# Relative attention: scores by whole query and key tiles in five pieces per group, sums turned in four parts

## What was changed

`natural` and `turned` go from six pieces per group to five. Before, the diagonal tiles of two heads were one piece (two masks of 512 columns, eight scores of 128) and the tiles off the diagonal two more kinds (384 columns; 256 and 128 columns). Now a query tile (or key tile, when turned) is scored with all the tiles that it sees in one matmul of 512, 384, 256 or 128 columns, and its mask covers only the diagonal tile of that matmul. `values` takes one matmul per head and key tile where it took two for three of the four tiles. `turn_sums` is issued in four parts between pieces, `values(y, 0)` moves from j = 4 to j = 2, and turning and projecting the output of the last sequence moves from the group p = 0 to p = 1. The load of the next input is issued right after the one before has been read.

```diff
-        TILES = (2, 1, 3, 0)
+        PIECES = 5
+        TILES = (0, 3, 1, 2)
...
-        FAR_AT = {0: 4 * P, 1: 7 * P, 2: 9 * P}
+        KEYS_AT = (0, 5 * P, 8 * P, 4 * P)
...
-            def diagonal(me, mask, left, right, tiles):
-                for a in range(2):
-                    pe.matmul(bank(me, a).rearrange("p (t c) -> p t c", t=TPS), rank["id_bf"][:], bc(mask, 1, TPS),
-                              start=True, stop=False, skip_group_check=True)
-                for n, t in enumerate(tiles):
-                    for a in range(2):
-                        done = score(bank(me, a)[:, P * n:P * (n + 1)], left(a, t, t + 1), right(a, t, t + 1), False)
-                return done
+            def shut(target, mask):
+                pe.matmul(target, rank["id_bf"][:], bc(mask, 1, target.shape[1]) if len(target.shape) == 3 else mask,
+                          start=True, stop=False, skip_group_check=True)
+
+            def score(target, left, right):
+                return pe.matmul(target, left, right, start=False, stop=True, skip_group_check=True)
...
-                if j < 2:
-                    done = diagonal(me, far_mask, q, k, TILES)
-                elif j < 4:
-                    for a in range(2):
-                        done = score(bank(me, a)[:, 0:3 * P], q(a, 3, 4), k(a, 0, 3), True)
-                else:
-                    for at, t in ((0, 2), (2, 1)):
-                        for a in range(2):
-                            done = score(bank(me, a)[:, P * at:P * (at + t)], q(a, t, t + 1), k(a, 0, t), True)
+                q = lambda t: qT[:, g, P * t:P * (t + 1)]
+                k = lambda r, n: kT[:, g, r, 0:P * n]
+                for a in range(2):
+                    b, r = bank(me, a), 2 * (j % 2) + a
+                    if j < 2:
+                        shut(b[:, 3 * P:4 * P], far_mask)
+                        done = score(b[:, 0:4 * P], q(3), k(r, 4))
+                    elif j < 4:
+                        shut(tiles_of(b, 2, 2), far_mask)
+                        score(b[:, 0:3 * P], q(2), k(r, 3))
+                        done = score(b[:, 3 * P:4 * P], q(0), k(r, 1))
+                    else:
+                        shut(every_second(b, 1), far_mask)
+                        for h in range(2):
+                            done = score(b[:, 2 * P * h:2 * P * (h + 1)], q(1), k(2 * a + h, 2))
                 done.then_inc(filled(me), 1)
...
-                pieces = [(kt, kt + 1, P * kt)]
-                if kt < TPS - 1:
-                    pieces.append((kt + 1, TPS, FAR_AT[kt]))
-                for lo, hi, at in pieces:
-                    for r in range(G):
-                        done = pe.matmul(O[32 * r:32 * (r + 1), P * lo:P * hi], va[:, s % 2, kt, G * g + r, :],
-                                         probs[:, r, at:at + P * (hi - lo)],
-                                         start=(kt == 0), stop=(lo == kt), skip_group_check=True)
+                at, n = KEYS_AT[kt], N - P * kt
+                for r in range(G):
+                    done = pe.matmul(O[32 * r:32 * (r + 1), P * kt:N], va[:, s % 2, kt, G * g + r, :], probs[:, r, at:at + n],
+                                     start=(kt == 0), stop=(kt == 2), skip_group_check=True)
...
-                for j in range(6):
+                for j in range(PIECES):
                     if y + 1 < GROUPS:
                         natural(y + 1, j)
+                    if j == 2 and p == 0 and s:
+                        turn_sums(s - 1, 2)
                     turned(y, j)
                     if j == 0 and p == 1 and s + 1 < B:
                         turn_input(s + 1)
                     if j == 1 and p == 0 and s:
-                        turn_sums(s - 1)
+                        turn_sums(s - 1, 0)
+                        turn_sums(s - 1, 1)
+                    if j == 2:
+                        if p == 0 and s:
+                            turn_sums(s - 1, 3)
+                        values(y, 0)
                     if j == 2 and y + 3 < GROUPS:
                         project(y + 3, 0)
-                    if j == 3 and p == 0 and s:
+                    if j == 2 and p == 1 and s:
                         turn_output(s - 1)
-                    if j == 4:
-                        values(y, 0)
-                    if j == 5 and p == 0 and s:
+                    if j == 4 and p == 1 and s:
                         project_output(s - 1)
...
                 values(y, 1)
                 if y + 1 < GROUPS:
                     turn_maxima(y + 1)
+                values(y, 3)
                 values(y, 2)
-                values(y, 3)
```

More of the change, by code:

```diff
@@ L252, in relative_attention @@
         sm = sb("a_sm", [P, TPS, H])
-        maxima = sb("a_maxima", [P, 2, G, TPS, 4])
-        top = sb("a_top", [P, G, TPS])
+        maxima = sb("a_maxima", [P, 2, G, 7])
         neg = sb("a_neg", [P, TPS, G, 32], F32R)
@@ L407, in _ @@
         def _(sp):
+            sp.dma_start(xa[:], normed[:, 0, :, :]).then_inc(xa_in, 16)
             for s in range(B):
-                if s:
-                    wait_m_filled(sp, ("x", s - 1))
-                sp.dma_start(xa[:], normed[:, s, :, :]).then_inc(xa_in, 16)
+                if s + 1 < B:
+                    wait_m_filled(sp, ("x", s))
+                    sp.dma_start(xa[:], normed[:, s + 1, :, :]).then_inc(xa_in, 16)
                 if s:
@@ L424, in join_queries @@
                 if y >= NG:
-                    wait_used(pool, ("turn", y - NG, 5))
+                    wait_used(pool, ("turn", y - NG, PIECES - 1))
                 pool.tensor_tensor(qT[:, y % NG, :], high[:, 0, :].bitcast(F32), lowT[:, 0, :], ALU.add).then_inc(joined, 1)
@@ L478, in _ @@
             keep_state(0)
-            pool.wait_ge(filled_in, 3 + G)
+            pool.wait_ge(filled_in, 2 + G)
             join_queries(0)
@@ L525, in near_terms, with tiles_of, every_second @@
                           start=True, stop=True).then_inc(filled(me), 1)
-            def score(target, left, right, start):
-                return pe.matmul(target, left, right, start=start, stop=True, skip_group_check=True)
-            def diagonal(me, mask, left, right, tiles):
-                for a in range(2):
-                    pe.matmul(bank(me, a).rearrange("p (t c) -> p t c", t=TPS), rank["id_bf"][:], bc(mask, 1, TPS),
-                              start=True, stop=False, skip_group_check=True)
-                for n, t in enumerate(tiles):
-                    for a in range(2):
-                        done = score(bank(me, a)[:, P * n:P * (n + 1)], left(a, t, t + 1), right(a, t, t + 1), False)
-                return done
+            def shut(target, mask):
[3 more added lines that the diff above has]
+                return pe.matmul(target, left, right, start=False, stop=True, skip_group_check=True)
+            def tiles_of(b, at, n):
+                return b[:, P * at:P * (at + n)].rearrange("p (t c) -> p t c", t=n)
+            def every_second(b, at):
+                return b.rearrange("p (h t c) -> p h t c", h=2, t=2)[:, :, at, :]
             def natural(y, j):
@@ L544, in natural @@
                 wait_slot(pe, me)
-                q = lambda a, t, n: qT[:, g, P * t:P * n]
-                k = lambda a, t, n: kT[:, g, 2 * (j % 2) + a, P * t:P * n]
-                if j < 2:
-                    done = diagonal(me, far_mask, q, k, TILES)
-                elif j < 4:
-                    for a in range(2):
-                        done = score(bank(me, a)[:, 0:3 * P], q(a, 3, 4), k(a, 0, 3), True)
-                else:
-                    for at, t in ((0, 2), (2, 1)):
-                        for a in range(2):
-                            done = score(bank(me, a)[:, P * at:P * (at + t)], q(a, t, t + 1), k(a, 0, t), True)
+                q = lambda t: qT[:, g, P * t:P * (t + 1)]
[13 more added lines that the diff above has]
+                            done = score(b[:, 2 * P * h:2 * P * (h + 1)], q(1), k(2 * a + h, 2))
                 done.then_inc(filled(me), 1)
@@ L563, in turned @@
                 wait_slot(pe, me)
[L564 to L574, removed]
+                k = lambda r, t: kT[:, g, r, P * t:P * (t + 1)]
+                q = lambda t: qm[:, y % 2, P * t:N]
+                for a in range(2):
+                    b, r = bank(me, a), 2 * (j % 2) + a
+                    if j < 2:
+                        shut(b[:, 0:P], far_mask_t)
+                        done = score(b[:, 0:4 * P], k(r, 0), q(0))
+                    elif j < 4:
+                        shut(tiles_of(b, 0, 2), far_mask_t)
+                        score(b[:, 0:P], k(r, 3), q(3))
+                        done = score(b[:, P:4 * P], k(r, 1), q(1))
+                    else:
+                        shut(every_second(b, 0), far_mask_t)
+                        for h in range(2):
+                            done = score(b[:, 2 * P * h:2 * P * (h + 1)], k(2 * a + h, 2), q(2))
```

(61 more changed lines are left out.)

## The computation

```python
scores = jnp.einsum('bhqd,bhkd->bhqk', Qh, Kh)
idx = _rel_index(S, S)              # clip(k - q, -2, 2) + 2
rel_k = rel_k_table[idx]
scores = (scores + jnp.einsum('bhqd,qkd->bhqk', Qh, rel_k)) / scale
causal = jnp.tril(jnp.ones((S, S), dtype=bool))
scores = jnp.where(causal[None, None], scores, jnp.asarray(-1000000000.0, scores.dtype))
attn = jax.nn.softmax(scores, axis=-1)
out = jnp.einsum('bhqk,bhkd->bhqd', attn, Vh)
rel_v = rel_v_table[idx]
out = out + jnp.einsum('bhqk,qkd->bhqd', attn, rel_v)
out = out.transpose(0, 2, 1, 3).reshape(B, S, E)
return out @ W_o + b_o
```

## Where the time went without the edit

| | |
|---|---|
| time, median of three | 4173.66 us (4173.25 to 4183.75) |
| profiled execution: its time, its span | 4166.46 us, 4164.5 us |
| TensorE matmul busy, whole span | 3801.8 us (91%) |
| VectorE, ScalarE, GpSimd busy, whole span | 3277.2, 2190.6, 2546.6 us |
| 295 to 360 us, 65 us inside the relative attention: TensorE, VectorE, ScalarE, GpSimd busy | 62.30, 36.43, 30.25, 28.83 us |
| granted TensorE clock there | 0.97 of full speed |

### One profiled run, no edit

The page is one execution under the profiler, slowest core; times in us unless marked ns, Lnnn a source line. Parts: engine busy times, 40 slices in busy tenths (PEclk is TensorE's granted clock), DMA queues, the critical chain, the costliest instruction groups (busy, mean ns, idle before and its releaser), DMA issues.

```text
span 4164.5 us, 168735 instructions
## 1 busy us (share of the span) xinstructions
PE 3801.8 (91%) x68864; PEld 2994.7 (72%) x68864; DVE 3277.2 (79%) x7032; ACT 2190.6 (53%) x3918; POOL 2546.6 (61%) x2998
## 2 busy tenths in 40 slices
PE   3999996999988999889999889998899998899998
PEld 2666674888866888657878667887578786678876
DVE  4555554999968999678989688997699896789976
ACT  1544443666535666435656356665366564466652
POOL 3444533787716788527778257875188782478770
PEclk9999997999999999999999999999899999999999
DMA  2000001222202222202222112221022221122210
GB/s 46 6 6 11 6 9 48 60 57 57 61 27 54 57 60 61 56 22 57 59 60 60 31 46 57 62 60 54 18 62 60 60 60 39 38 57 59 63 49 21
DMA packets 155115, 191.48 MB, mean 46 GB/s; under 512 B 56390, under 2 KB 77892, under 8 KB 153540
## 3 DMA queue, kind: packets, MB, share of 16 engines
q1 hardware_dynamic: 154308, 180.27, 17.0%
HBM read 22.61 MB, written 2.10 MB: 6 GB/s over the span
## 4 chain that ended last, share of the span: by engine, by line
PE 75%; DVE 5%; issue 3%; ACT 1%; POOL 0%; DVEq 0%; DMA 0%; SPq 0%; ACTq 0%; POOLq 0%
PE PS L1213 18%; PE PS L1199 9%; PE PS L1333 9%; PE PS L1201 8%; PE PS L1237 8%; PE PS L1200 8%; PE PS L1223 7%; PE PS L1383 3%; PE PS L1327 2%; PE PS L1361 1%; PE PS L1349 1%; PE PS L1354 1%; DVE ss L1610 1%; DVE t L1603 1%; DVE m L1615 1%
## 5 line engine op out<-in xcount | busy, mean ns | idle before, releaser
L1151 POOL TENSOR_TENSOR t<-t 128x1024 f32<-128x1024 f32 x384 | 909.1, 2374 | 324.8 <-DVE t L1605 324.4
L1435 ACT ACTIVATE va<-PS 128x512 f32<-128x512 f32 x384 | 230.1, 599 | 983.2 <-PE PS L1201 983.1
L1156 POOL TENSOR_TENSOR t<-t,rn 128x1024 f32<-128x1024 f32 x384 | 723.8, 1907 | 31.1 <-POOL rn L145 31.1
L1199 PE MATMUL PS<-w_hi,xh 128*128 128x512 f32 x1152 | 519.5, 451 | 74.9 <-DVE xl L1047 63.2
L1603 DVE TENSOR_TENSOR t<-PS,rope 128x512 f32<-128x512 f32 x768 | 521.2, 679 | 25.5 <-ACT sq L1466 24.7
L1466 ACT ACTIVATE sq<-PS 128x512 f32<-128x512 f32 x768 | 455.5, 594 | 33.8 <-PE PS L1201 13.6
L1213 PE MATMUL PS<-constants,t 128*128 128x128 f32 x3072 | 449.4, 280 | 22.0 <-POOL t L1156 22.0
L1201 PE MATMUL PS<-w_lo,xh 128*128 128x512 f32 x1152 | 465.7, 404 | 0.0
L1200 PE MATMUL PS<-w_hi,xl 128*128 128x512 f32 x1152 | 464.6, 403 | 0.0
L1610 DVE TENSOR_REDUCE ss<-sq 128x16 f32<-128x1024 f32 x384 | 447.9, 1206 | 0.0
L1213 PEld LDWEIGHTS PS<-constants,t 128*128 128x128 f32 x3072 | 357.7, 143 | 69.6 <-POOL t L1156 25.8
(11 more groups left out here) (171 smaller groups left out, 8128.1 us busy)
## 6 DMA issues: line engine op xcount, KB each, us to landing
vs<-va SPq DMA_DIRECT2D x768, 130.0 KB
vs<-va SPq DMA_DIRECT2D x768, 65.0 KB
t<-in_L_ffn_Wqkv SPq DMA_DIRECT2D x6, 1536.0 KB, 6.6
w_out<-in_L_ffn_Wo SPq DMA_DIRECT2D x6, 512.0 KB, 7.5
a_normed<-in_L_attn_x SPq DMA_DIRECT2D x8, 256.0 KB, 4.7
a_xa<-a_normed SPq DMA_DIRECT2D x8, 256.0 KB, 3.3
a_xo<-in_L_attn_x SPq DMA_DIRECT2D x8, 256.0 KB, 3.0
out<-total SPq DMA_DIRECT2D x8, 256.0 KB, 3.5
```

The source lines that it names most:

```text
L1151: pool.tensor_tensor(mine[:, i, :], mine[:, i, :], t2[:, i, :], ALU.add).then_inc(done, 1)
L1156: pool.tensor_tensor(h, h, bc(rn[:, H * i:H * (i + 1)], 2, HB), ALU.mult).then_inc(done, 1)
L1199: pe.matmul(out, hi, w_hi, start=True, stop=False)
```

## Timing with the edit

New time over old: 0.9833, so faster.

The changed kernel takes 4107.38 us (median of four runs, 4096.48 to 4113.51) against 4173.73 for the kernel before: a ratio of 0.9833, with a 95% interval of 0.9807 to 0.9858, so about 70 us less.

What follows compares the result with a forecast made beforehand. The prediction took TensorE as the limit in relative attention. Its terms, 18 + 9 + 14 = 41 us, came off 4173.66 us to give 4132 us, range 4106 to 4158.

Steps and rivals of the forecast that it cites:

- the stage: The first stage, relative attention, some 550 us of the 4173.66, where the change was to act; the later stage untouched.
- the price of one matmul: TensorE in relative attention: 0.048 us per matmul, on top of 0.40 ns per column.
- all three terms: Relative attention: fewer score and mask matmuls 18 us, fewer value matmuls 9 us, better balance of the queue 14 us.
- I had 14: TensorE's queue in relative attention: more even pieces remove a third of about 41 us of stalls, 14 us.
- the two largest waits: TensorE's stalls on the maxima, 20.0 us, and the projection's split, 11.6 us, in 420 us; about 41 over the stage.
- I had 18: Scores and masks in relative attention: twelve fewer matmuls save 0.58 us per group, 18 us over 32 groups.
- I had 9: Values in relative attention: 28 to 16 matmuls per group, twelve fewer at half the price, 9 us.
- The way to the other side: Relative attention: scores each waiting 0.16 us for their mask to drain, 3.2 us per group, kernel about 4235 us.

## Review

### Why the prediction was wrong

The direction, the stage and the price of one matmul were right; the sizes of all three terms were not, and their errors cancel in part. I had forecast 41 us less, 4132 us; by the measured ratio the kernel takes about 4104 us, just below the range of 4106 to 4158 (the median of its own runs, 4107.38, stands at that edge). The relative attention lost 75 us, from 609.0 to 534.0; the forecast had counted it as some 550 us long.

- **Main cause: the five even pieces, 42 us; I had 14.** TensorE's queue alternates pieces that VectorE reads with pieces that ScalarE reads. A pair of old 384-column pieces asked TensorE for some 0.8 us against a VectorE reduction of 0.95, a pair of diagonal pieces for 2.6 against 1.23, so the queue stalled at the short ones. A new pair takes 1.43 to 1.54 us against 1.22. With the score matmuls cut back to their old widths but the new pieces kept, the stage took 567.3 us, 41.8 less than the 609.0 before; the new order of the work on the old pieces alone took 606.1, only 3.0 less. So the pieces, with the order and the merged values that came with them, carry 39 to 42 us.

  The failed step is the sentence that counted "a third" of the two largest waits, 31.6 us over 420 or 41 over the stage, because the rest would be hidden under running matmuls. In the runs nearly all of the waiting was time. Read from start to start where nothing holds them, the old pieces of a group add up to about 8.7 us, and the new pieces with the old widths to about 8.8 (an estimate from TensorE's timelines): what the queue asks for did not fall. Yet a sequence of four groups at full clock went from 72.60 to 67.31 us. And the waits of the weight loads for a slot, those for no marked cause left out, went from 83 to 37 us over the stage, by the rows of both kernels. Some of them the forecast had not counted at all: 12.7 us for the exponentials and 16.6 for VectorE's reading of V, of which 0.5 was left. Three of the rows before, over the stage (total us, times, longest):

```profile
PEld a_SL L528 <- DVE a_maxima L773: 24.3, 24, 2.0
...
PEld a_SL L516 <- ACT a_probs L702: 10.3, 15, 0.7
...
PEld a_SL L516 <- DVE a_va L759: 9.3, 16, 0.8
```

  The idle time of TensorE's matmuls shows less than half of this. It fell by 18.4 us, from 47.7 to 29.3, and the recorded busy time by 23.4, from 561.3 to 538.0, with the same scores: waits stand inside the busy time as well. One such wait in the kernel before, from the timelines of TensorE and of its weight loads: a turned pair of 384 columns, 0.40 us or less where nothing holds it, passes 0.72 us to the next start. The matmuls' rows mark no wait there, the weight load of the next marks 0.42 us.

```profile
418.03 0.62 PE L528 MATMUL a_SL<-a_qm,a_kT 128*128 128x384 f32 x2
418.75 0.91 PE L523 MATMUL a_SL<-a_w_all,a_xT 128*128 128x384 f32 x2
...
418.75 0.30 PEld L523 LDWEIGHTS a_SL<-a_w_all,a_xT 128*128 128x128 f32 x2 [0.42 <-DVE a_va L759]
```

- **The score widths: 33 us; I had 18.** The price, 0.048 us per matmul, held: 24 narrower score matmuls per group cost 0.048 us each in a sequence at full clock, and 0.052 over the whole stage, in which two groups also ran at a lower clock. The failed step is the count. I took the net number of score and mask matmuls, 64 to 52 per group. But 24 scores went and 12 masks came, and the masks cost next to nothing: with the same scores, twelve masks more brought the pieces of a group from about 8.7 to 8.8 us. The masks' bf16 weights load in 98 ns on record, the scores' float32 ones in 193; that this is the reason was not tried. The Trainium skill, in "TensorE: Matmul & The Clock Gate", section "Weight-path perf modes — Fast Weight Load (FWL) and DoubleRow", says that the fast load of 128 weights is on for types other than FP32; the two durations agree with it.

- **The values: 0 us where TensorE is the limit; I had 9.** With these matmuls of the changed kernel cut in two again, twelve more per group at the same columns, the groups that TensorE fills changed by 0.01 to 0.03 us (16.52, 14.77 and 16.95 us against 16.51, 14.74 and 16.93). The stage did take 8.7 us more in the one execution of that kernel, because the granted clock fell to 0.90 in six fourth groups and to 0.83 in one first group. Whether the cut made it fall is open; if it did, about 9 us came out by luck, and not through the price per matmul.

- **The sums in four parts: not in the forecast at all.** In the kernel before, these parts alone saved 1.0 us. In the changed kernel, putting the sums back in one block of 3.8 us cost 15.6 us, since the granted clock fell to 0.50 behind the block. A first group at a mean clock of 0.91 or 0.92 took 1.7 us more than at full clock in the changed kernel (18.2 against 16.51), but only 0.3 to 0.4 more in the kernel before (20.62 to 20.78 against 20.34), where the queue had waits to hide it in. The parts are what keeps the gain of the pieces, and the 15.6 are not to be added to the 42.

- **The way to the other side did not come.** I feared 0.16 us for each score that has to wait for its mask to drain. A mask and the score on top of it follow each other at 0.04 us in the records, and the pair fits into 0.36 us.

- **What was given back.** In the fourth group of a sequence TensorE got 1.7 us lighter and the group only 0.2 us shorter: more of VectorE's small operations now fall onto GpSimd's. The lines of after, VectorE's timeline and GpSimd's, one operation of the same kind before, and TensorE's three stretches of idle time in that group:

```profile
383.16 2.48 DVE L815 TENSOR_TENSOR a_d<-a_s,a_neg 128x16 f32<-128x16 f32 x2
...
391.20 1.14 DVE L797 TENSOR_SCALAR a_sm<-a_sm 128x64 f32<-128x64 f32 x1
```

```profile
383.08 2.52 POOL L448 TENSOR_TENSOR a_prod<-a_near 128x512 f32<-128x512 f32 x2 [4.69 <-DVE a_va L773]
...
390.96 1.33 POOL L440 TENSOR_TENSOR a_xo<-a_xo,a_bias 128x512 f32<-128x512 f32 x1
```

```profile
434.62 0.20 DVE L784 TENSOR_SCALAR a_sm<-a_sm 128x64 f32<-128x64 f32 x1
```

```profile
386.30 0.23 PE L529 MATMUL a_SL<-mask_bf,id_bf 128*128 128x128 bf16 x1 [0.71 <-DVE a_qm L822]
...
393.53 0.28 PE L529 MATMUL a_SL<-mask_bf,id_bf 128*128 128x256 bf16 x1 [1.29 <-DVE a_maxima L786]
...
398.78 0.44 PE L607 MATMUL a_M<-constants,a_neg 128*128 128x128 f32 x2 [0.47 <-DVE a_neg L809]
```

  The same operation on 64 elements took 0.20 us before and 1.14 now, ending when GpSimd's ends; the pair that made `a_d` takes 2.48 us here, 1.29 at this place before, and 0.28 at 398.76 us with GpSimd idle. The Trainium skill, in "SBUF — State Buffer", section "SBUF: two separate sides", says that VectorE and GpSimd share one port pair under an exclusive lock: an operation of VectorE in a two-port mode or with two inputs from SBUF is blocked for the whole of a GpSimd instruction that came first. The trace agrees for the pair, whose operations have two inputs. Each of TensorE's three waits, 2.47 us in all, ends on VectorE, two directly behind a long operation and one on such an operation itself (`a_neg`, 1.17 us in place of 0.19). That this collision is what holds the fourth group is read from these rows and was not tried; in one sequence of the same execution, where `a_d` did not collide, the fourth group took 14.57 us in place of 15.45.

### What to carry to other kernels

Where a queue feeds several engines through a few buffers, give its pieces equal lengths, so that from one piece for a reader to the next piece for it the queue is busy a little longer than the reader needs: here that was worth more than the shorter work. Count prices by kind of matmul, not by a net number: a narrow score before a float32 weight load cost 0.05 us, a bf16 mask or a 32-column value matmul almost nothing. And estimate waits by comparing the same piece where it is held and where it is free, since here the matmuls' idle time gave 18 of the 42 us, and by all waits for buffers, not the two largest alone.

### What was not expected of the hardware

The clock fell while TensorE's records had no gap: a block of sixteen 36-column matmuls over 3.8 us was followed by about 3.5 to 7 us at 1.2 GHz in all seven first groups of the changed kernel with the sums in one block. In the kernel before, the same block let the clock fall in five of seven sequences (first groups at 0.84 to 0.92) and left it at 1.00 in two.

The place of a narrow matmul matters. With the scores cut at the diagonal, the natural piece ran a mask, 384 and 128 columns, twice, and the turned one a mask, 128 and 384. TensorE's timeline:

```profile
371.93 0.23 PE L529 MATMUL a_SL<-mask_bf,id_bf 128*128 128x128 bf16 x1
...
372.64 0.23 PE L529 MATMUL a_SL<-mask_bf,id_bf 128*128 128x128 bf16 x1
...
373.47 0.60 PE L508 MATMUL a_M<-constants,a_xa 128*128 128x128 f32 x4
```

The natural piece takes 0.71 us, what it takes with 512 columns in one matmul, and the turned one 0.83. So in these two pieces the 128-column score was free where the load behind it was the masks' short bf16 one, and cost 0.05 to 0.06 us where a float32 load followed.
